# A gated recurrence beside expert feed-forward layers: the order of a transpose and a product on TensorE, and the step of one seed

**Profile.** How to read it: one execution, slowest core, us unless ns; L and a number is a source line. 1 busy time by engine, 2 the same in 40 slices (tenths; PEclk the granted TensorE clock), 3 DMA queues, 4 the chain that set the end, 5 groups by cost and what they waited for, 6 DMA issues and landing times.

```text
span 1899.4 us, 97811 instructions
## 1 busy us (share of the span) xinstructions
PE 1853.4 (98%) x38961; PEld 1633.5 (86%) x38962; DVE 1453.8 (77%) x11494; ACT 712.9 (38%) x3785; POOL 198.8 (10%) x515
## 2 busy tenths in 40 slices
PE   8999999999999999999999999999999999999988
PEld 8888888888898888988888888888988888888765
DVE  5687877778787786877778787787877878777776
ACT  4333433434333333333333334343433334333322
POOL 0110101101020110101101011010101101011000
PEclk9999999999999998999999999999999999999998
DMA  9000000000000000000000000000000000000000
GB/s 318 3 4 5 5 4 5 5 4 5 5 4 5 4 4 5 4 5 5 4 5 5 4 5 5 4 5 5 4 4 5 4 5 4 4 4 4 5 4 4
DMA packets 16903, 23.38 MB, mean 12 GB/s; under 512 B 3584, under 2 KB 15159, under 8 KB 16444
## 3 DMA queue, kind: packets, MB, share of 16 engines
q1 hardware_dynamic: 15280, 17.05, 2.6%
q10 hardware_dynamic: 1164, 0.07, 0.0%
HBM read 15.01 MB, written 2.10 MB: 9 GB/s over the span
## 4 chain that ended last, share of the span: by engine, by line
PE 89%; DVE 5%; ACT 3%; issue 2%; DMA 0%; SPq 0%; DVEq 0%
PE y_ps L736 18%; PE up_ps L718 18%; PE r_ps L841 13%; PE c_ps L841 12%; PE c_ps L820 6%; PE r_ps L820 6%; PE z_ps L841 5%; PE z_ps L850 4%; ACT rc_tanh_ps L403 3%; DVE h_cur L644 2%; DVE p_cur L618 1%; PE z_tanh_ps L758 1%; PE c_ps L752 1%; PE z_ps L752 1%; PE r_ps L752 1%
## 5 line engine op out<-in xcount | busy, mean ns | idle before, releaser
L718 PE MATMUL up_ps<-feat,up_w 128*128 128x128 f32 x2528 | 519.2, 302 | 0.3 <-DMA up_w<-in_L_cond_ew 0.3
L736 PE MATMUL y_ps<-hidden,down_w 128*128 128x128 f32 x2528 | 513.6, 300 | 0.0
L817 PEld LDWEIGHTS <-u_high 128*128 128x128 f16 x4096 | 400.7, 98 | 8.8 <-issue 0.8
L403 ACT ACTIVATE rc_tanh_ps<-r_ps 128x4 f32<-128x4 f32 x1024 | 161.8, 158 | 592.2 <-PE r_ps L841 592.1
L718 PEld LDWEIGHTS up_ps<-feat,up_w 128*128 128x128 f32 x2528 | 363.5, 190 | 1.4 <-ACT hidden L392 0.6
L736 PEld LDWEIGHTS y_ps<-hidden,down_w 128*128 128x128 f32 x2528 | 361.4, 190 | 0.4
L841 PEld LDWEIGHTS r_ps<-h_cur,u_mid 128*128 128x128 f16 x4096 | 253.5, 96 | 115.7 <-issue 54.4
L841 PEld LDWEIGHTS c_ps<-p_cur,u_mid 128*128 128x128 f16 x4096 | 253.5, 96 | 111.7 <-issue 33.3
L841 PE MATMUL r_ps<-h_cur,u_mid 128*128 128x20 bf16 (+5 forms) x4096 | 338.3, 179 | 0.0
L841 PE MATMUL c_ps<-p_cur,u_mid 128*128 128x40 bf16 (+10 forms) x4096 | 338.0, 180 | 0.0
L644 DVE TENSOR_TENSOR_SCAN h_cur<-rc_tanh_ps,blend 128x8 f32<-128x8 f32 x1024 | 177.7, 174 | 171.4 <-ACT rc_tanh_ps L403 169.8
(11 more groups left out here) (151 smaller groups left out, 3765.2 us busy)
## 6 DMA issues: line engine op xcount, KB each, us to landing
up_w<-in_L_cond_ew SPq DMA_DIRECT2D x4, 1024.0 KB, 9.7
down_w<-in_L_cond_ew SPq DMA_DIRECT2D x4, 1024.0 KB, 10.3
x_rows<-in_x SPq DMA_DIRECT2D x8, 256.0 KB, 5.2
out<-out_rows SPq DMA_DIRECT2D x128, 16.0 KB, 1.8
up_w<-in_L_cond_sw SPq DMA_DIRECT2D x1, 1024.0 KB, 12.4
down_w<-in_L_cond_sw SPq DMA_DIRECT2D x1, 1024.0 KB, 13.2
cf<-in_L_cond_C_r SPq DMA_DIRECT2D x1, 256.0 KB, 9.7
cf<-in_L_cond_C_z SPq DMA_DIRECT2D x1, 256.0 KB, 9.9
```

What stands on the lines that cost most here:

```text
L403: act.activation((tanh_r, tanh_z, c_now)[g].rearrange("p (m b) -> p m b", b=B), before_tanh, ACT.Tanh, scale=0.5 / GAIN).then_inc(act_done, 1)
L718: last = mm(up_ps[n % 2][:, 0:COLS], up_w[:, e, k, j * P:(j + 1) * P], feat[:, k, c * COLS:(c + 1) * COLS], start=(k == 0), stop=(k == KC ...
L736: last = mm(y_ps[:, m * COLS:(m + 1) * COLS], down_w[:, e, j, m * P:(m + 1) * P], hidden[:, n % TILES_HELD, :], start=False, stop=(m == KC ...
L817: pe.ldweights(w[:, g, k, m * P:(m + 1) * P])
```

**Old kernel.**

| what | us |
|---|---|
| time, median of 3 (lowest, highest) | 1899.76 (1898.28, 1903.29) |
| the profiled execution's own time | 1901.32 |
| its span | 1899.4 |
| TensorE (PE) busy | 1853.4 |
| VectorE (DVE) busy | 1453.8 |
| ScalarE (ACT) busy | 712.9 |
| GpSimd (POOL) busy | 198.8 |
| scan's start to first reset product's start, usual step (at 481.66) | 0.23 |
| the same, step with turn and feed-forward product (at 460.12) | 0.33 |
| the same, step with turn and filler (at 402.31) | 0.27 |

**Task.**

```python
# stage 1: every token goes through four experts and a shared branch
for e in range(4):
    h = gelu(x @ ew1[e] + eb1[e])              # 256 -> 1024
    y = h @ ew2[e] + eb2[e]                    # 1024 -> 256
    out = out + w_be[:, e] * mask[e] * y       # one weight per sequence; some thirds masked
x = x + out + gelu(x @ sw1 + sb1) @ sw2 + sb2
# stage 2: a gated recurrence over the 1024 tokens
def step(h, xs):
    z = sigmoid(xzt + h @ U_z + vz)            # update gate
    r = sigmoid(xrt + h @ U_r + vr)            # reset gate
    hh = tanh(xht + r * h @ U + vh)            # candidate
    return (1.0 - z) * h + z * hh
x = x + scan(step, x)
```

**Change tried.** Each turn now follows the product of its place, where it led it; the number of places and the products in them stay the same. The steps of the candidate's seeds are now computed: even steps from 22 whose step before has no GELU, hence no scaling on GpSimd. For this kernel they come out as 24 and 28; before they were 24 and 26. The seeds of the other gates stay.

```diff
     TURNS = [(t, 1) for t in range(1, CT, STEPS)]
-    for slot in TURNS:
-        SIDE[slot].append((TURN, 0, 0))
+    places = lambda t, w: 1 + w - ((t, w) in TURNS)
...
-            while units and len(SIDE[t, w]) < 1 + w:
+            while units and len(SIDE[t, w]) < places(t, w):
                 SIDE[t, w].append(units.pop(0))
...
-            while projections[w] and len(SIDE[t, w]) < 1 + w:
+            while projections[w] and len(SIDE[t, w]) < places(t, w):
                 SIDE[t, w].append((PROJECT, *projections[w].pop(0)))
     assert not any(projections.values())
+    for slot in TURNS:
+        SIDE[slot].append((TURN, 0, 0))
-    SEEDS = {(24, 0): (C, 0), (26, 0): (C, 1), (24, 1): (R, 0), (26, 1): (R, 1), (28, 1): (Z, 0), (30, 1): (Z, 1)}
+    c_seeds = [t for t in range(22, CT, 2) if t - 1 not in GELU_STEP][:KC]
+    SEEDS = {**{(t, 0): (C, m) for m, t in enumerate(c_seeds)}, (24, 1): (R, 0), (26, 1): (R, 1), (28, 1): (Z, 0), (30, 1): (Z, 1)}
```

**Forecast.** Each step was taken to end in a ring (last candidate product, tanh, scan, first reset-gate product), with TensorE 98% busy. Turns 5.1 + seed 1.4 = 6.5 us; 1899.8 - 6.5 = 1893.3 us, 8 in 10 between 1889.5 and 1897.5.

**Outcome.** The kernel needs nearly the same time, 0.33% less.

In six runs each the kernel after took 1893.22 us (median; 1890.0 to 1893.5) and the kernel before 1897.93 us (1896.49 to 1903.29): ratio of the mean times (1892.3 and 1898.7 us) 0.9967, with a 95% interval of 0.9952 to 0.9981. The profiled executions have spans of 1899.4 us before and 1891.5 us after, at a granted clock of 0.991 in both.

The account below looks back on a forecast made before the run.

Parts of the forecast that it names:

- the 0.20 us of the wait: TensorE's idle time for the blend ahead of a leading turn; only 0.33 - 0.23 = 0.10 us of it was to be recovered.
- the scan sets the step: Step after a turn: with the product in the idle time, held by the scan again, first reset-gate product 0.23 us after it.
- The turn's terms: Turns beside the recurrence, before the last chunk: 45 with a feed-forward product x 0.10 + 14 with a filler x 0.04 = 5.1 us.
- the last chunk's four turns: Four of the 63 turns beside the recurrence: the filler stays behind the turn as before, so no gain was counted.
- The seed's step: Second candidate seed, step 26 to 28: its step falls from 1.87 to the usual 1.78 us, 15 x 0.09 = 1.4 us.
- The way to the other side: Transposes or their later wait hold the first reset product 0.15 us more in 59 steps, about 1907 us; given little.
- the 0.3% that the prediction drew as its border: Whole kernel's time: chances of faster by over 0.3% 0.60, within 0.3% 0.34, slower by over 0.3% 0.06.

**Why the prediction was right, and what it sized too small.**

**Main cause: the product behind the turn held up the next step, and now it runs ahead of it.** Before, TensorE's weight load stood idle for 0.20 us ahead of each turn, until VectorE had read the update gate's tanh, and the product behind the turn held up the reset gate's first product of the next step. The kernel before, step 33 of the fourth chunk:

```profile
459.79 0.15 DVE L638 SCALAR_TENSOR_TENSOR blend<-z_tanh_ps,half_h 128x4 f32<-128x4 f32 x1
...
460.00 0.11 PEld L758 LDWEIGHTS z_tanh_ps<-ident,out_feat 128*32 128x32 f32 x2 [0.20 <-DVE blend L638]
460.00 0.39 PE L758 MATMUL z_tanh_ps<-ident,out_feat 128*32 128x128 f32 x2
...
460.23 0.39 PE L736 MATMUL y_ps<-hidden,down_w 128*128 128x128 f32 x2
460.34 0.10 PEld L817 LDWEIGHTS <-u_high 128*128 128x128 f16 x1
```

After, the product runs in that time. With the order of turn and product changed alone the kernel took 1893.17 us against 1898.97 us, ratio 0.9969 (0.9959 to 0.9979), beside 0.9967 for the whole change. The steps with a turn and a product fell from 1.89 to 1.78 us between scans.

In step 1 the filler is shorter than the wait, and in the kernel after the turn still waits there:

```profile
402.78 0.11 PEld L760 LDWEIGHTS z_tanh_ps<-ident,out_feat 128*32 128x32 f32 x2 [0.17 <-DVE blend L640]
...
402.90 0.10 PEld L819 LDWEIGHTS <-u_high 128*128 128x128 f16 x1
```

The step still fell from 1.83 to 1.78 us. So the gain is not the wait that is filled, but the work that no longer stands between the turn and the reset gate's weights.

**The gain is 0.11 us a turn, not the 0.20 us of the wait.** The prediction took the difference in the time from scan to first reset product (0.33 against 0.23 us) and not the wait, because below that the scan sets the step. That held. With one of the turn's two transposes left out of the kernel after, the steps still took 1.77 to 1.78 us in the first 15 chunks. Before, the two transposes kept TensorE 0.23 us (460.00 to 460.23), so an estimate for one is 0.11 us, and by that much the steps would have fallen if TensorE's own work had set them.

**The turn's terms were sized a little low.** The prediction gave 0.10 us to each of 45 turns with a product and 0.04 us to each of 14 with a filler, 5.1 us. By the medians from scan to scan it is 0.11 and 0.05 us, 45 x 0.11 + 14 x 0.05 = 5.7 us. One step's rows, read to 0.01 us, stood for all 45: over all of them the median from scan to first reset product was 0.34 us before and 0.23 us after. The prediction was right to leave out the last chunk's four turns, whose steps took 1.83 us in both kernels.

**The seed's step.** The prediction gave 15 x 0.09 = 1.4 us to the candidate's second seed, which moves out of a step in which VectorE's copy of the scaled state is stretched into one in which it is not. Measured: step 25 fell from 1.86 to 1.77 or 1.78 us and step 27, where the seed now follows, did not rise, so 15 x 0.08 = 1.2 us. With the seed moved alone the ratio was 0.9998 (0.9985 to 1.0012), so this term rests on the steps and not on the total. With both candidate seeds moved behind a scaling on GpSimd both their steps took 1.86 us, so a seed costs beside a scaling, and not in one step alone. Nor does either cost anything by itself: steps with a stretched copy and no seed, and the step with a seed and an unstretched copy, took 1.77 to 1.78 us. The kernel before at step 25:

```profile
445.46 0.17 DVE L644 TENSOR_TENSOR_SCAN h_cur<-rc_tanh_ps,blend 128x8 f32<-128x8 f32 x1 [0.17 <-ACT rc_tanh_ps L403]
445.78 0.40 POOL L283 TENSOR_TENSOR hidden<-hidden,nothing 128x128 f32<-128x128 f32 x1 [1.38 <-ACT hidden L392]
445.82 0.39 DVE L649 TENSOR_SCALAR half_h<-h_cur 128x4 f32<-128x4 f32 x1
446.12 0.21 DVE L654 SCALAR_TENSOR_TENSOR out_feat<-h_cur,h_unscale,feat 128x4 f32<-128x4 f32 x1
446.25 0.28 DVE L564 COPY c_ps<-gate_bias 128x128 f32<-128x128 f32 x1
```

When GpSimd starts to scale a hidden tile just before VectorE's copy of the scaled state, that copy takes 0.39 us where it takes 0.17 us otherwise; the output's sum and the seed follow late, and the next reset product on VectorE starts about 0.09 us late. All 429 copies of 0.38 us or more in the kernel before started 0.03 to 0.04 us after a scaling and ended 0.02 to 0.03 us after it. No run leaves the scalings out, so that they stretch the copy rests on these times.

The Trainium skill's page "SBUF — State Buffer", section "Who interferes with whom", says that VectorE's `tensor_scalar` in its two-port mode and a GpSimd operation contend for a shared pair of ports, and that "the other **fully blocks** (not throttle)". The trace agrees in time: the scaling takes 0.40 us, and the copy, a `tensor_scalar` that starts 0.04 us behind it, ends 0.03 us after it (445.82 + 0.39 against 445.78 + 0.40). That the copy runs in the two-port mode no trace here shows.

**The way to the other side did not open.** The prediction allowed for transposes directly ahead of the reset gate's weight load to hold its first product longer than before, 0.15 us in 59 steps. After, the weights are loaded from 0.05 us after the scan's start (460.48 against 460.43) and are there 0.08 us ahead of the product, the same spare time as in a usual step before (481.71 + 0.10 against 481.89). In all 45 turn steps with a product the reset gate's first product started 0.22 to 0.23 us after the scan.

**The sum.** Predicted 6.5 us; 5.7 + 1.2 = 6.9 us by the steps; 1899.4 - 1891.5 = 7.9 us by the two spans. The other steps read 0.001 us shorter each in the profiled execution of the kernel after, about 1 us in all, and that is most of the difference between 6.9 and 7.9 us. The clock is not behind the gain: stretches at half clock added about 4.8 us to the steps before and 5.1 us after. By run times it is 1897.93 - 1893.22 = 4.7 us by the medians of six runs, and 0.0033 x 1897.93 = 6.3 us by the ratio of means, with an interval from 3.6 to 9.1 us. That interval holds the predicted 6.5 us and also gains under the 0.3% that the prediction drew as its border.

**Luck in the time itself.** The predicted 1893.3 us is 0.1 us off the median, and that nearness is partly luck. It started from 1899.8 us, the median of three runs, and six runs gave 1897.93 us, 1.9 us less; the gain by the medians was 1.8 us less than predicted. The two cancel, with runs that differ by 3.5 us (after) and 6.8 us (before).

**What to carry to other kernels.**

Where a queue in order holds a piece of work that waits beside one that is ready, let the ready one lead, so that less stands behind the waiting one. The gain goes only down to the next dependence, here 0.11 of 0.20 us, and is read as the difference between that step and its usual neighbour. In the last chunk, where the turn still leads its filler, its four steps stayed 0.05 us above the usual 1.78 us. Two small delays can each fit in the slack and overrun it together: a bulk write was free in a step without a GpSimd scaling and cost 0.08 us in one with it. A term of 1 us in 1900 us couldn't be seen in the run times here (0.9985 to 1.0012 for the seed moved alone), but the start-to-start times of single steps, taken as medians over all chunks, show it.

**What the runs showed of the hardware beyond this.**

**Short stretches at half clock.** Much of the scatter between the profiled executions lies in a few steps, mostly near the seams of chunks, in which TensorE was granted half its clock; they change place from one execution to the next. The kernel before, by 2 us stretches (stretch: us; busy us and instructions of PE, PEld, DVE, ACT and POOL; granted clock; DMA share; GB/s):

```profile
729.00:731.00 2.00, 2.00 (x40) 1.60 (x40) 1.33 (x12) 0.62 (x4) 0.00 (x0) 1.00 0.00 0
731.00:733.00 2.00, 1.67 (x39) 1.14 (x38) 1.84 (x15) 0.49 (x3) 0.00 (x0) 1.00 0.05 12
733.00:735.00 2.00, 2.00 (x40) 1.85 (x40) 1.49 (x15) 0.49 (x3) 0.00 (x0) 0.84 0.00 0
735.00:737.00 2.00, 2.00 (x37) 1.94 (x36) 0.95 (x9) 0.49 (x3) 0.00 (x0) 0.50 0.00 0
...
749.00:751.00 2.00, 2.00 (x36) 1.69 (x33) 0.98 (x9) 0.77 (x4) 0.00 (x0) 0.50 0.00 0
751.00:753.00 2.00, 2.00 (x43) 1.66 (x42) 1.54 (x13) 0.87 (x5) 0.42 (x2) 0.89 0.01 4
```

From about 734 to 751 us the granted clock is 0.50, which is 1.2 of 2.4 GHz. TensorE had been busy for 1.67 of the 2.00 us from 731 us, and fully before and after that. Steps there took up to 2.55 us. Another such stretch lay at 284 us. In the kernel after they lay at 273, 284, 1427 and 1656 us (the first and the last 30 us of the span, which have more of them in both kernels, are left out here). Measured over the first 15 chunks as the time from scan to scan over the median of the same step, they added about 4.8 us before, 5.1 us after, 3.0 us with half of each turn left out and 0.9 us with both candidate seeds behind a scaling. The Trainium skill's page "TensorE: Matmul & The Clock Gate", Part 1, says that the clock gate was seen at these two levels only; the full stretches at 0.50 agree. What starts a stretch in one run and not in the next was not tried.

**The copy beside GpSimd is stretched often.** Before, VectorE's scaled copy of the state took 0.38 us or more in 429 of 1024 steps. Without a seed behind it this cost nothing that the steps show: step 21 has it and took 1.78 us.
